# A class-token transformer tower: token stage reordered, and the order of the first image's work changed

## The diff under test

In the token stage VectorE's sides and series steps are interleaved, over three pairs of buffers instead of one or two; the head sums of the class row (L504) follow the first product instead of the second; the zeroing of cp is divided in another way among VectorE, GpSimd and ScalarE; the third class projection stands ahead of the weight sums on TensorE; and ScalarE's placings and splits change places, the last split now ahead of the last features_out. In the image block the transposes read rows without the affine, and VectorE applies it per partition to the turned rows, as it copies them out of PSUM, for every image; GpSimd still makes the affine rows, later, for the class part. The class row's remaining work is in three parts: part 0 (one direction and scc) behind the first transposes, part 1 (turning the directions) behind the first key projections, part 2 (its output projection, and the scaling of Wo) in the attention's slot 1. For image 0, "kt0" stands ahead of "v00".

```diff
-    def tensor(self, pe):
+    def tensor(self, pe, part):
         mm, psum, wt, blocks = self.nc.tensor.matmul, self.psum, self.wt, self.blocks
-        self.direction(1)
-        for c in range(PAIRS):
-            mm(psum[2][0:HEADS, 0:1], blocks[:, 2, c, :], self.ones[:, :], start=(c == 0), stop=(c == PAIRS - 1))
-        for c in range(PAIRS):
-            last = mm(psum[0][0:HEADS, 0:DIM], blocks[:, 3, c, :], wt.wo[:, c, :], start=(c == 0), stop=(c == PAIRS - 1))
-        last.then_inc(self.class_done, 1)
-
-        pe.wait_ge(self.directions_ready, 1)
-        for c in range(LC):
-            for which in range(2):
-                lo = (2 * c + which) * HEADS
-                last = self.nc.tensor.transpose(psum[1][:, lo:lo + HEADS], self.directions[:, which, c * P:(c + 1) * P],
-                                                wt.ident[0:HEADS, 0:HEADS])
-        last.then_inc(self.turned, 1)
-
...
+        if part == 0:
+            self.direction(1)
+            for c in range(PAIRS):
+                last = mm(psum[2][0:HEADS, 0:1], blocks[:, 2, c, :], self.ones[:, :], start=(c == 0), stop=(c == PAIRS - 1))
+            last.then_inc(self.class_done, 1)
+        if part == 1:
+            pe.wait_ge(self.directions_ready, 1)
+            for c in range(LC):
+                for which in range(2):
+                    lo = (2 * c + which) * HEADS
+                    last = self.nc.tensor.transpose(psum[1][:, lo:lo + HEADS], self.directions[:, which, c * P:(c + 1) * P],
+                                                    wt.ident[0:HEADS, 0:HEADS])
+            last.then_inc(self.turned, 1)
+        if part == 2:
+
+            for c in range(PAIRS):
+                last = mm(psum[7][0:HEADS, 0:DIM], blocks[:, 3, c, :], wt.wo[:, c, :], start=(c == 0), stop=(c == PAIRS - 1))
+            last.then_inc(self.class_done, 1)
+
+    def scalar(self, act, part):
+
+        if part == 2:
+            act.wait_ge(self.class_done, 2)
+            self.nc.scalar.activation(self.wt.wo[:, :, :], self.wt.wo[:, :, :], ACT.Copy,
+                                      scale=self.wt.unscale[:, 1:2]).then_inc(self.wo_scaled, 1)
+
+    def vector(self, dve, part):
         copy, psum, wt = self.nc.vector.tensor_copy, self.psum, self.wt
+        if part == 0:
+            dve.wait_ge(self.directions_done, 2)
+            copy(self.directions[:, :, :].rearrange("p a n -> p (a n)"), psum[7][0:HEADS, :]).then_inc(self.directions_ready, 1)
+            dve.wait_ge(self.class_done, 1)
+            copy(wt.scc[:, :], psum[2][0:HEADS, 0:1]).then_inc(self.copied, 1)
+        if part == 1:
+            dve.wait_ge(self.turned, 1)
+            copy(wt.w[:, :, UC:UC + 2 * HEADS],
+                 psum[1][:, 0:2 * LC * HEADS].rearrange("p (c n) -> p c n", c=LC)).then_inc(self.copied, 1)
+        if part == 2:
+            dve.wait_ge(self.class_done, 2)
+            copy(wt.z[:, :], psum[7][0:HEADS, 0:DIM]).then_inc(self.copied, 1)
+
+    def wait_copied(self, eng, n):
+
+        eng.wait_ge(self.copied, n)
...
-    CLEAR_DVE, CLEAR_POOL = 40, 88
+    CLEARED = (0, 40, 64, 104, P)
...
-        sum_cols = psum[3][:, 2 * P:2 * P + 4]
+        sum_cols = misc[:, 176:180]
...
+            tail = cp[:, :, CLEARED[3]:CLEARED[4], :]
+            run(tail, ones[:, 0:ROWS].unsqueeze(1).unsqueeze(1).to_broadcast([P, 2, CLEARED[4] - CLEARED[3], ROWS]),
+                ACT.Copy, scale=0.0).then_inc(clear_act, 1)
...
-                    run(im_copy[:, :], im[0], ACT.Copy).then_inc(copy_ready, 1)
+                    run(first_re, re[:, 0, :], ACT.Copy).then_inc(copy_ready, 1)
...
             place(0, 1)
             place(1, 0)
             place(1, 1)
+            place(2, 0)
+            split_high(0)
             features_out(0)
-            place(2, 0)
             place(2, 1)
-            split_high(0)
+            split_high(1)
             features_out(1)
-            split_high(1)
+            place(3, 0)
             features_out(2)
-            place(3, 0)
             place(3, 1)
+            split_high(2)
             features_out(3)
             act.wait_ge(tokens.stored, 16 * BLOCKS)
             for q in (2, 3):
                 tokens.spread(act, BLOCKS - 1, q)
-            split_high(2)
...
+            class_projection(2, wv_in)
             pe.wait_ge(sums_ready, 4)
-            pe.wait_ge(start_ready, 2)
             mm(sum_cols, ones[:, :], sums[:, :], start=True, stop=True).then_inc(summed, 1)
-            class_projection(2, wv_in)
             for k in range(BLOCKS):
                 product(k)
-                if k == 1:
+                if k == 0:
...
+            left_room = first[0][:, :], first[1][:, :], states[:, :, :].rearrange("p n h -> p (n h)")
+            right_room = turned[:, :], psum[4][:, :], psum[3][:, :]
+            reader = {}
+            pieces = [0]
+
+            def multiply(view, left, right):
+
+                n = pieces[0] % 3
+                pieces[0] += 1
+                u, v = view(left_room[n]), view(right_room[n])
+                if n in reader:
+                    dve.wait_ge(*reader[n])
+                go(tt(u, *left, ALU.mult))
+                return n, u, v, go(tt(v, *right, ALU.mult))
+
+            def side_products(k, i):
 
                 hs = slice(k * WIDE, (k + 1) * WIDE)
                 full = [P, WIDE, NC, HALVES]
-                if k >= 2:
+                src = [(inputs_r[r][:, hs, :].unsqueeze(3).to_broadcast(full),
+                        shifted[:, i, r, hs, :].unsqueeze(2).to_broadcast(full)) for r in range(2)]
+                return multiply(lambda x: x.rearrange("p (h c a) -> p h c a", h=WIDE, c=NC), *src)
+
+            def side_difference(k, i, n, u, v, mark):
+
+                if k >= 2 and i == 0:
                     dve.wait_ge(placed, 2 * LC * (k - 1))
-                for i in range(2):
-                    src = [(inputs_r[r][:, hs, :].unsqueeze(3).to_broadcast(full),
-                            shifted[:, i, r, hs, :].unsqueeze(2).to_broadcast(full)) for r in range(2)]
-                    go(tt(wide(first[i]), *src[0], ALU.mult))
-                    link(tt(wide(turned), *src[1], ALU.mult))
-                    tt(side[k % 2][:, i, :, :, :], wide(first[i]), wide(turned), ALU.subtract).then_inc(side_ready, 1)
-                    dve.wait_ge(side_ready, 2 * k + i + 1)
-
-            def lengthen(k):
+                upto(mark)
+                tt(side[k % 2][:, i, :, :, :], u, v, ALU.subtract).then_inc(side_ready, 1)
+                reader[n] = side_ready, 2 * k + i + 1
+
+            def series_products(k, lo):
 
                 hs = slice(k * WIDE, (k + 1) * WIDE)
                 full = [P, WIDE, 16]
-                wide = lambda x: x[:, :].rearrange("p (h b) -> p h b", b=16)
-                dve.wait_ge(series_ready, k + 1)
-                dve.wait_ge(fixed_ready, 2)
-                for lo in (33, 49):
-                    go(tt(wide(first[0]), series[:, hs, lo - 16:lo], trace16[:, hs].unsqueeze(2).to_broadcast(full), ALU.mult))
-                    link(tt(wide(turned), series[:, hs, lo - 32:lo - 16], norm16[:, hs].unsqueeze(2).to_broadcast(full),
-                            ALU.mult))
-                    ins = tt(series[:, hs, lo:lo + 16], wide(first[0]), wide(turned), ALU.subtract)
-                    if lo == 33:
-                        link(ins)
-                    else:
-                        ins.then_inc(grown, 1)
-                        dve.wait_ge(grown, k + 1)
+                if lo == 33:
+                    dve.wait_ge(series_ready, k + 1)
+                    dve.wait_ge(fixed_ready, 2)
+                return multiply(lambda x: x.rearrange("p (h b) -> p h b", b=16),
+                                (series[:, hs, lo - 16:lo], trace16[:, hs].unsqueeze(2).to_broadcast(full)),
+                                (series[:, hs, lo - 32:lo - 16], norm16[:, hs].unsqueeze(2).to_broadcast(full)))
+
+            def series_difference(k, lo, n, u, v, mark):
+
+                upto(mark)
+                ins = tt(series[:, k * WIDE:(k + 1) * WIDE, lo:lo + 16], u, v, ALU.subtract)
+                if lo == 33:
+                    done = go(ins)
+                    reader[n] = dve_step, done
+                    return done
+                ins.then_inc(grown, 1)
+                reader[n] = grown, k + 1
 
...
-            sides(0)
-            sides(1)
+            s00 = side_products(0, 0)
+            s01 = side_products(0, 1)
+            side_difference(0, 0, *s00)
+            s10 = side_products(1, 0)
+            side_difference(0, 1, *s01)
+            s11 = side_products(1, 1)
+            side_difference(1, 0, *s10)
+            l0 = series_products(0, 33)
+            side_difference(1, 1, *s11)
             operand_scales()
-            lengthen(0)
-            sides(2)
+            s20 = side_products(2, 0)
+            half0 = series_difference(0, 33, *l0)
+            l1 = series_products(1, 33)
```

(107 more changed lines are left out.)

## The computation

```
K = 2 * Re(sum_n C B dA**l)                      # per channel, l = 0..255, dA from log_dt, A; 64 states
h = concat([cls_tok, K], tokens)                 # C comes from x: 32 images, 256 channels, 64 states
# attention: 16 heads of 64, DIM = 256, 256 tokens and one class row
xn = ln_w * layernorm(layernorm(h)) + ln_b
q, k, v = xn @ Wq, xn @ Wkv                      # q and k are RMS-normed per head, with gammas
h = h + (softmax(q @ k.T) @ v) @ Wo
# feed-forward on h' = layernorm(h): M = 64, 16 hidden each
s = h' @ Win + b ; h = h + (relu(s * W1 + b1) . W2 + b2) @ Wout + bout
```

## The kernel as it stood

| | |
|---|---|
| time, median of 3 runs | 398.14 us (397.49 to 398.87) |
| the profiled execution's own time | 400.44 us |
| its span on the slowest core, core 1 | 398.7 us |
| spans of the 8 cores | 392.3 to 398.7 us |
| granted TensorE clock of core 1, mean | 0.914 |
| busy on core 1: PE, DVE, ACT, POOL | 307.0, 299.0, 238.4, 130.5 us |
| first VectorE instruction of the image block | at 80.79 us |
| chain that ended last, share of the span: PE, DVE, issue, ACT | 38%, 21%, 10%, 8% |

### Its profile

How to read it: one execution, slowest core, us unless ns; L and a number is a source line. 1 busy time by engine, 2 the same in 40 slices (tenths; PEclk the granted TensorE clock), 3 DMA queues, 4 the chain that set the end, 5 groups by cost and what they waited for, 6 DMA issues and landing times.

```text
span 398.7 us, 8602 instructions; the slowest of 8 cores (392.3 to 398.7 us)
## 1 busy us (share of the span) xinstructions
PE 307.0 (77%) x3158; PEld 229.9 (58%) x3158; DVE 299.0 (75%) x867; ACT 238.4 (60%) x619; POOL 130.5 (33%) x114
## 2 busy tenths in 40 slices
PE   1945546487799689978997987889898889969842
PEld 1945435234546458756675755667676677856521
DVE  7889959334368977898777589978968997967365
ACT  3388343206167776885744589695579896486123
POOL 6498970032506325173033207203321320100010
PEclk9999956879579989999997999999999999999965
DMA  7992034400000000000000000000000000000000
GB/s 208 242 298 76 28 59 65 64 0 0 2 0 2 0 2 2 2 2 0 3 2 0 2 2 2 0 2 2 26 2 2 2 0 2 29 2 2 0 26 28
DMA packets 8977, 11.86 MB, mean 30 GB/s; under 512 B 4692, under 2 KB 7000, under 8 KB 8808
## 3 DMA queue, kind: packets, MB, share of 16 engines
q1 hardware_dynamic: 8408, 11.18, 10.8%
q10 hardware_dynamic: 528, 0.13, 0.3%
HBM read 9.21 MB, written 2.10 MB: 28 GB/s over the span
## 4 chain that ended last, share of the span: by engine, by line
PE 38%; DVE 21%; issue 10%; ACT 8%; POOL 2%; DVEq 0%; POOLq 0%; ACTq 0%
PE bank L1386 8%; DVE i_scaled L1661 4%; PE bank L1409 4%; PE bank L1336 4%; PE bank L1351 4%; PE bank L1400 3%; DVE i_pt L1676 3%; PE bank L1322 3%; PE bank L1457 3%; DVE i_g L1881 2%; ACT i_e L1529 2%; DVE i_ss L1806 2%; ACT i_pt L1545 1%; PE bank L177 1%; DVE turning L1854 1%
## 5 line engine op out<-in xcount | busy, mean ns | idle before, releaser
L1529 ACT ACTIVATE i_e<-bank,i_nb,i_rq 128x256 f32<-128x256 f32 x128 | 71.6, 571 | 3.4 <-DVE i_scaled L1661 3.3
L1661 DVE TENSOR_SCALAR_CACHE_REDUCE i_scaled<-bank,i_nrq,i_nru 128x256 f32<-128x256 f32 x128 | 64.2, 539 | 2.6 <-PE bank L1322 2.3
L1545 ACT ACTIVATE i_pt<-bank 128x512 f16<-128x512 f32 x64 | 38.7, 605 | 30.5 <-PE bank L1336 30.3
L1676 DVE TENSOR_TENSOR i_pt<-bank,i_pt 128x512 f16<-128x512 f32 x64 | 44.1, 689 | 16.2 <-ACT i_pt L1545 15.7
L1386 PE MATMUL bank<-k_w,i_xnt 128*128 128x512 f16 x192 | 50.6, 404 | 7.2 <-DVE i_xnt L1751 6.3
L1351 PE MATMUL bank<-i_v,i_pt 128*128 128x64 f16 x768 | 34.1, 195 | 22.6 <-DVE i_pt L1676 16.4
L1281 POOL TENSOR_TENSOR i_rk<-i_ss,k_half 128x16 f32<-128x16 f32 x8 | 23.2, 2904 | 82.5 <-DVE i_ss L1811 82.5
L1351 PEld LDWEIGHTS bank<-i_v,i_pt 128*128 128x128 f16 x768 | 28.0, 100 | 37.1 <-DVE i_pt L1676 30.0
L1336 PE MATMUL bank<-k_consts,i_e 128*128 128x128 f32 x256 | 41.5, 286 | 0.0
L1281 POOL TENSOR_TENSOR i_rq<-i_ss,k_half 128x16 f32<-128x16 f32 x8 | 23.3, 2917 | 39.7 <-DVE i_ss L1755 39.7
L1386 PEld LDWEIGHTS bank<-k_w,i_xnt 128*128 128x128 f16 x192 | 18.9, 104 | 27.6 <-ACT i_ce L1593 4.9
(11 more groups left out here) (268 smaller groups left out, 675.5 us busy)
## 6 DMA issues: line engine op xcount, KB each, us to landing
k_w<-wkv SPq DMA_DIRECT2D x2, 1024.0 KB, 15.4
d_w_t<-wqk_t SPq DMA_DIRECT2D x1, 2048.0 KB, 24.4
k_w<-wq SPq DMA_DIRECT2D x1, 1024.0 KB, 8.0
k_wo<-wo SPq DMA_DIRECT2D x1, 1024.0 KB, 27.0
tokens<-turning SPq DMA_DIRECT2D x4, 256.0 KB, 2.2
out<-x_all SPq DMA_DIRECT2D x4, 256.0 KB, 2.2
x_all<-tokens SPq DMA_DIRECT2D x14, 64.0 KB
t_ct<-x SPq DMA_DIRECT2D x1, 512.0 KB, 5.1
```

Of the source, the lines that this page charges most:

```text
L1529: run(e[h % EXP_BUFS][:, t, :], score_bank(b, h)[:, t * SEQ:(t + 1) * SEQ], ACT.Exp, scale=rq[b.parity][:, t, h:h + 1], bias=nb[:, t, h:h ...
L1545: run(pt[h % 2][:, 0, :, :].rearrange("p k q -> p (k q)"), psum[TURN_BANK][:, :], ACT.Copy).then_inc(s["phi_ready"], 1)
L1661: ts(scaled[t][:, :], score_bank(b, h)[:, t * SEQ:(t + 1) * SEQ], nrq[:, t, h:h + 1], nru[:, t, h:h + 1], ALU.mult, ALU.min, accum_out=nb[ ...
L1676: tt(lo, psum[TURN_BANK][:, :], hi, ALU.subtract).then_inc(s["pt_copied"], 1)
```

## Measured

Change in run time: -0.85%.

The changed kernel took 395.02 us (median), the kernel before 398.33 us beside it: ratio 0.9915, 95% interval 0.9895 to 0.9935. That is faster by 3.4 us, where 11.0 us had been forecast.

The account below looks back on a forecast made before the run. One chain up to the first attention slot (VectorE's token stage, the last tokens' DRAM trip, TensorE's class-row matmuls) was taken as the bound. 2.0 + 4.4 + 3.2 + 3.2 + 1.2 - 3.0 = 11.0 us, so 387.1 us, range 382.5 to 392.5.

Parts of the forecast that it names:

- Step 1: Token stage: VectorE's small step takes 2.31 us beside GpSimd's 2.23 us clearing; moving the clearing saves 2.0 us.
- Step 2: Token stage: VectorE's 4.39 us wait for the class row's head sums goes, as they are read later; 4.4 us less.
- Step 3: Start of the image block: last weight split put ahead, 2.5 us allowed for the tokens' load; 3.2 us less.
- Step 4: Before the first key projection: GpSimd's affine leaves the chain, the class row's output projection moves behind; 3.2 us less.
- Step 5: First image's attention: keys turned ahead of values; 1.2 us less.
- Step 6: Filling attention and every image: output projection, Wo's scaling and VectorE's two affine instructions for one copy give back 3.0 us.

## Looking back

### Why the forecast of 387.1 us was wrong

The direction was right, the size was not: 11.0 us were forecast, 3.4 us came (395.02 against 398.33 us, ratio 0.9915). The forecast gave 9.6 us to the token stage and 1.4 us net to the new order of the image block. The runs give 7.7 us to the first and take 4.3 us for the second, so the larger error is the image block's: 5.7 of the 7.6 us.

**The main cause.** All of the gain is the token stage's, and the new order of the image block throws away more than half of it. With the new token stage and the old image block the kernel took 390.4 us (ratio 0.9806, about 7.7 us faster). With the old token stage and the new image block it took 399.2 us beside 398.8 for the kernel before (0.9994, no difference). Together they give 0.9915: the second half costs 4.3 us once the first is in. The main reason is a wait that the first half makes. The block of the images now begins near 71 us, but its tokens come at 75 us; they are normed and turned after that. The class row's matmuls need no tokens. In the old order they stand first, begin at 70.93 us (core 2 of that run) and are mostly hidden. In the new order they stand behind the first transposes and in slot 1, where TensorE is what everything waits for. With all three parts moved ahead again, and nothing else changed, the kernel took 392.3 us (0.9851): 2.6 of the 4.3 us come back. The remaining 1.8 us are hardly clear of the noise; in that run TensorE waits 1.6 us for a copy that the old order had hidden, and what else there may be stays open.

**Step 1, the clearing beside VectorE's small step (2.0 us forecast).** Right for the step itself, 2.1 us; the gain ahead of the sides was larger. The step fell from 2.31 to 0.22 us, and the work ahead of it, also stretched beside a clearing (2.58 us for centring the class row, 0.23 after), came earlier too. The first side product starts at 29.59 us before and at 24.58 us after on the slowest cores: 5.0 us. Of these, 3.6 us are there when the transition's real part is ready (13.29 and 9.73 us), which is what the clearings had held up. The rest comes in the squaring chain, where the start values' products now read one operand from PSUM (L580 took 0.55 us, L592 takes 0.29); that the PSUM operand is what shortens them was not tried. The Trainium skill, in "SBUF — State Buffer", section "SBUF: two separate sides", says that VectorE in a two-port mode and GpSimd take one pair of ports as an exclusive lock, and that the one that comes second waits for the whole instruction. The trace agrees: the 2.31 us step began with the 2.23 us clearing and ended 0.08 us behind it.

**Step 2, the head sums of the class row read later, so that VectorE does not wait for them (4.4 us forecast).** The 4.39 us of idle time are gone. The last copy of the tokens ends 11.0 us earlier (71.4 to 60.4 us), more than steps 1 and 2 had counted together (6.4); 5.0 of these are there at the first side product, and some 6 come behind it, from this step and the interleaving of VectorE's work together. What each is worth alone was not tried.

**Step 3, the last weight split off the path (3.2 us forecast).** This step failed. It allowed 2.5 us from the issue of the last spreading transfer, which brings the tokens into x_all, to their arrival, and held the weight split for what ended the wait. The load takes 5.3 to 5.5 us from that issue, so in the kernel before the tokens came about when the split ended. On six of its eight cores the first statistic waited 0.38 to 0.88 us for the tokens after the split; on core 0 the split ended at 79.58 us:

```profile
74.16 0.91 ACTq L149 DMA_DIRECT2D x_all<-tokens  x2
...
77.23 2.35 DVE L674 SCALAR_TENSOR_TENSOR k_w<-k_w,k_scale,k_w 128x2048 f16<-128x2048 f32 x1 [5.59 <-ACT k_w L426]
...
80.46 0.75 DVE L1647 BATCH_NORM_STATS2 i_bn<-x_all 128x6 f32<-128x256 f32 x2 [0.88 <-DMA x_all<-tokens]
```

So moving the split alone could buy next to nothing (read from the traces; no run has it alone). The trip through DRAM is the limit, and it got longer. The tokens leave and come back in four groups. Their copies now follow each other in 3.7 to 5.6 us (6.8 to 9.4 before), so the last store waits until the third group's spreading has been issued (60.4 to 63.7 us) and lands behind that group's packets: 5.1 us from its issue to the first spreading behind it (63.7 to 68.8), where it was 3.0 (71.4 to 74.4). From the last copy to the first statistic it is 14.5 us, 9.0 before. So the 11.0 us became 5.5. With the last store put ahead of the third group its issue came 4.0 us earlier but the first statistic only 1.6 us (392.7 us, ratio 0.9858): the packets of the last two groups alone take 8.4 us there, and the last group's 3.7 us, with 0.9 us ahead and 1.5 us behind, where it runs by itself. A group is 256 KB, so this is 62 to 71 GB/s while packets move. The packets are small: on core 4 of the changed kernel the trace counts 4288 under 512 B from 40 to 80 us, the stretch of all 16 spreading transfers. The Trainium skill, in "DMA: Bandwidth & Descriptors", section "Specifications", puts the least transfer for full rate at 512 B; the trace agrees in direction, as the page of the changed kernel's profile has up to 346 GB/s for a slice in which the weights come in.

**Step 4, affine and class output out of the first image's chain (3.2 us forecast).** It came, but not as a gain over the new token stage: from the first statistic to the first key projection it is 9.1 us, 12.1 before, and with the new token stage under the old order 8.3 us. There the class row's matmuls run from before the tokens' arrival on, and GpSimd's affine holds the transposes back by 0.34 us only (core 2), so there was almost nothing left to take out of the chain. This step failed too.

**Step 5, keys ahead of values (1.2 us forecast).** Wrong. With the values put first again the first score came 2.1 us later (1.2 of them were there before the exchange), the ninth exponential 0.4 us earlier, and the time was the same (395.2 us, ratio 0.9908). Up to there TensorE does one piece after the other, and exchanging two changes only which comes first.

**Step 6, given back in the filling attention by the class row's output projection, the scaling of Wo and VectorE's affine (3.0 us forecast).** Too small: 5.7 us are lost between the first and the ninth exponential, a stretch of 16.5 us (10.8 before). With the class parts ahead of the transposes it is 12.7 us, with the values first 13.8, with both 10.9. So the class parts cost 3.8 us here, close to the 3.7 us of the output projection on TensorE, and the rest is what the exchange of step 5 had moved ahead of the first exponential. What VectorE's affine costs in the later images was not measured. Slots 0 to 2 of the changed kernel, core 4, TensorE only:

```profile
100.61 2.74 PE L1451 MATMUL bank<-k_w,i_xnt 128*128 128x512 f16 x6
...
103.28 3.69 PE L199 MATMUL bank<-k_wo,d_blocks 128*16 128x256 f32 x16
...
106.91 2.76 PE L1451 MATMUL bank<-k_w,i_xnt 128*128 128x512 f16 x12
...
109.60 0.83 PE L1387 MATMUL bank<-i_kt,i_qt 64*128 64x256 f16 x12
```

There is no gap between these: a value projection, the class row's output, a value and a key projection, and only then the next scores. (The first of them took 2.74 us for 6 matmuls at a granted clock of 0.50, the third 2.76 us for 12 at 1.00.) Moving 3.6 us from the head of a TensorE chain to its middle saves nothing: with the old token stage this order left the time as it was (399.2 beside 398.8 us).

**And the slowest core.** The gain of the mean over the cores was 4.9 us, that of the slowest 3.8 us, and the first statistic now comes 3.0 us apart on the eight cores instead of 1.0. That this spread of arrivals is what pulls the ends apart is argued from the traces and was not tried. Nor was it tried what the class parts in their old inner order would give beside the new affine. With them ahead in the new inner order and the values first, only this inner order and the place of the affine differ from the run with the new token stage alone, and that kernel took 393.8 us (0.9882 against 0.9806), 3.0 us more; TensorE's wait of 1.6 us for a copy explains part of it.

### What to carry to other kernels

Before a stage is shortened, look at what arrives next and when: here 11.0 us of engine time became 5.5 us, because the last store had to wait 3.3 us for the group ahead of it and then landed 2.1 us more slowly behind that group's packets. And before other work is moved out of the way of a load, measure the load: it took 5.3 us, not the 2.5 us that had been assumed, so there was nothing behind it to win. Once a wait is there, work that needs nothing of what is waited for belongs ahead of it (putting it back there gave 2.6 us); a reorder that was neutral against the old stage (0.9994) cost 4.3 us against the new one. An earlier first score or first exponential is no gain by itself: read a moment behind the stretch that one engine fills.

### What the runs showed of the hardware

A transfer that was issued while many small packets were on their way took much longer to land: in the changed kernel the tokens' first store, with the queues empty, was followed by its spreading 2.2 us after its issue (46.1 to 48.3 us), the last, behind a group of spreading, after 5.1 us.

The same 16 matmuls of a direction took 3.61 us at the end of the token stage and 5.35 us after TensorE had been idle for 15.31 us waiting for the tokens and had then run four transposes. The windows of the changed kernel on core 4; each row has the busy times of PE, PEld, DVE, ACT and POOL, then the granted clock, then the DMA engines' share and GB/s:

```profile
59.48:63.10 3.62, 3.61 (x29) 1.45 (x19) 2.12 (x1) 0.60 (x1) 0.00 (x0) 1.00 0.30 48
79.45:84.80 5.35, 5.35 (x24) 2.18 (x24) 2.23 (x4) 0.00 (x0) 0.00 (x0) 0.67 0.00 0
```

A granted clock of 1.00 is 2.4 GHz; 0.67 is a mean of stretches at 1.2 and at 2.4 GHz. So the wait is followed by a second cost, 1.7 us of TensorE's chain. It is no new cost of this change: on core 1 of the kernel before, the same 16 matmuls took 5.17 us at 0.69 after 5.97 us of idle time.
